# A sparse transformer block on one core: expert tiles of 256 rows, and the last stage shared between three engines

## The chip, the cores and the metric

One core of one Trainium2 chip. The time is device microseconds of one execution of the whole program; the times of before are the median and the extremes of three runs, and one more execution was taken with a profile.

## What is computed

Input x has 4 sequences of 1024 rows of 256 numbers, fp32.

```
x = x + layernorm(latent_attention(layernorm(x)))        # 16 heads, causal, latent width 32, rotary
n = layernorm(x)
h = layernorm(n + attention(n) @ w_o) * g1 + b1          # 16 heads, causal
probs = softmax(h @ wg)                                  # 8 experts; the best two, weights renormalised
y[e] = gelu(h @ w1[e] + bb1[e]) @ w2[e] + bb2[e]         # 256 -> 1024 -> 256
moe = sum over the two chosen experts of weight * y[e]
x = x + layernorm(layernorm(h + moe) * g2 + b2)
```

4096 rows with two experts each are 8192 expert rows.

## The kernel before

The program runs stage after stage: weights composed, latent projections, first attention, projections between, second attention, `after_attentions` (h and the router's logits), `route` (the place of each row in a list sorted by expert, and the expert of each tile), `scatter_and_split` (rows scattered to DRAM by their place; weights split in an fp16 and a bf16 part, kept in SBUF), `experts` and `combine`. Each stage is a block in which every engine has its own instruction list; engines meet by semaphores, and a block ends when all are done.

`experts` works on tiles of 128 sorted rows. Each expert's rows are padded to whole tiles, so the number of tiles is fixed at the worst case, 2 x 32 + 8 = 72, and all are computed; the expert is read from a table into a register. A tile is loaded, turned by TensorE (`turn`, L1197, two transposes), split in high and low parts on the way out of PSUM by ScalarE (L1259) and VectorE (L1294). `first_product` (L1210) has the weights as stationary and the turned rows as moving operand: 8 blocks of 128 hidden units, six matmuls each, 128 columns. ScalarE takes each block through the gelu (L1269), VectorE splits the result (L1303, L1305), and `second_product` (L1224) has the hidden rows as stationary and w2 as moving operand, 8 blocks of three matmuls with 256 columns. VectorE adds the bias (L1312) and SyncE's queue stores the tile. The tensors of the hidden tile (`ps_h`, `act_f`, `ah`, `al`) exist twice, for even and odd tiles. TensorE's order, in a loop whose pass covers two tiles, is turn, first product of one tile, second product of the tile before, and so on alternating.

`combine` gathers, for each of the 4096 rows, the two expert rows by indirect DMAs that GpSimd issues (L1374, 64 of 128 rows), in 8 chunks of 4 tiles of 128 rows. VectorE does all the arithmetic on a chunk: the weighted sums (L1425, L1429), mean and variance (L1455, L1460), normalisation (L1467), gain and shift (L1435, L1437), again statistics and normalisation, and the addition of x (L1474). ScalarE has only the square roots (L1410), TensorE nothing. VectorE's list is a loop whose step has the first norm of a new chunk beside the second norm of the chunk before. SyncE loads all of h and x1 at the start and stores the results.

Zeros are written to the sorted rows' tensor in 8 transfers during the second attention (`attention`, L1573, L1683), its size following the number of tiles.

## Time and profile before

| what | value |
|---|---|
| median of 3 runs (lowest, highest) | 2517.69 us (2515.7, 2521.44) |
| the profiled execution | 2516.39 us |
| its span | 2514.7 us |
| TensorE matmul busy | 1999.8 us, 80% |
| TensorE weight loads busy | 1295.3 us, 52% |
| VectorE busy | 1548.0 us, 62% |
| ScalarE busy | 1056.8 us, 42% |
| GpSimd busy | 394.6 us, 16% |

Busy time is a share of the whole span, over stages with different limits. The expert stage lies about between 1890 and 2381 us, the last stage from 2384 us to the end. In the rows further down PE is TensorE, PEld its weight loads, DVE VectorE, ACT ScalarE, POOL GpSimd, SP SyncE; a matmul's own duration includes its way through the array, so successive matmuls overlap, and their pitch is read from their starts.

### The profile page before, as it was taken

How to read it: one execution, taken by the hardware profiler on the slowest of the kernel's cores; microseconds unless marked ns; L12 is line 12 of the kernel's file. 1: busy time of each engine (PE TensorE's matmuls, PEld its weight loads, DVE VectorE, ACT ScalarE, POOL GpSimd, SP SyncE). 2: the span in 40 equal slices, each digit the busy share in tenths (PEclk: the TensorE clock that was granted, in tenths of full speed). 3: DMA queues.
4: the chain of work that ended last, by engine and by line, in shares of the span. 5: the costliest groups of instructions: out<-in, count | busy, mean ns of one | idle time of the engine just before them, and what ended most of it. 6: DMA issues, size and time to landing. Idle time of an engine off the chain costs nothing. (4 is left out here: it accounts for less than half of the span.)

```text
span 2514.7 us, 43821 instructions
## 1 busy us (share of the span) xinstructions
PE 1999.8 (80%) x13288; PEld 1295.3 (52%) x13289; DVE 1548.0 (62%) x4509; ACT 1056.8 (42%) x2514; POOL 394.6 (16%) x469
## 2 busy tenths in 40 slices
PE   5888579999999879449999999976009999999800
PEld 3444245555555456225555555555007778788600
DVE  3888567777877345148777777446434444444379
ACT  0112126666666623106666666721224334333300
POOL 0000001111111144011111111100670000000072
PEclk9999859999999989759999999987559999999955
DMA  2555575555555056565555444032671111111172
GB/s 112 168 170 163 156 150 113 111 113 113 111 113 103 12 186 216 181 133 133 156 156 157 138 117 119 11 113 92 230 255 41 38 40 39 38 38 39 52 238 75
DMA packets 227671, 297.80 MB, mean 118 GB/s; under 512 B 90784, under 2 KB 168608, under 8 KB 226000
## 3 DMA queue, kind: packets, MB, share of 16 engines
q1 hardware_dynamic: 217168, 263.43, 38.1%
q0 software_dynamic: 8064, 26.42, 3.0%
q10 hardware_dynamic: 2304, 6.29, 1.2%
q8 instruction: 66, 1.08, 0.2%
q14 instruction: 69, 0.57, 0.1%
HBM read 183.65 MB, written 111.15 MB: 117 GB/s over the span
## 5 line engine op out<-in xcount | busy, mean ns | idle before, releaser
L1769 ACT ACTIVATE a_p<-a_st 128x512 f32<-128x512 f32 (+3 forms) x1536 | 680.6, 495 | 399.4 <-PE a_st L1804 385.5
L1698 DVE CUSTOM_DVE_ANT_0 a_kept<-a_r,mask 128x128 f32<-128x128 f32 (+3 forms) x1024 | 455.2, 485 | 146.8 <-PE a_r L1786 146.7
L1804 PE MATMUL a_st<-a_q,a_k 98*128 98x512 f32 (+3 forms) x1536 | 525.8, 383 | 17.7 <-DMA a_q<-a_mrow 6.2
L1786 PE MATMUL a_r<-a_k,a_q 96*128 96x512 f32 (+3 forms) x1536 | 453.8, 374 | 106.8 <-DMA a_k<-k_high 98.2
L1804 PEld LDWEIGHTS a_st<-a_q,a_k 98*128 98x128 f32 x1536 | 282.6, 189 | 238.5 <-ACT a_p L1769 176.2
L1786 PEld LDWEIGHTS a_r<-a_k,a_q 96*128 96x128 f32 x1536 | 292.2, 199 | 186.3 <-DMA a_k<-k_high 99.0
L1701 DVE TENSOR_REDUCE a_mx<-a_r 128x1 f32<-128x512 f32 x512 | 329.2, 685 | 84.4 <-PE a_r L1786 80.3
L1823 PE MATMUL a_o<-a_p,a_v 128*32 128x512 f32 (+3 forms) x3072 | 338.0, 513 | 0.0
L1680 POOL TENSOR_SCALAR_AFFINE_SELECT a_p<-a_p 128x512 f32<-128x512 f32 x256 | 162.3, 634 | 947.0 <-ACT a_p L1769 947.0
L1210 PE MATMUL ex_h<-ex_xh,w_high 128*128 128x128 f16 x1152 | 247.0, 226 | 0.2
L1210 PE MATMUL ex_h<-ex_xl,w_high 128*128 128x128 bf16 x1152 | 239.8, 220 | 0.0
L1210 PE MATMUL ex_h<-ex_xh,w_low 128*128 128x128 f16 x1152 | 239.4, 219 | 0.0
L1269 ACT ACTIVATE ex_gelu<-ex_h,bb 128x128 f32<-128x128 f32 x576 | 164.6, 369 | 157.6 <-PE ex_h L1210 157.6
L1303 DVE CAST ex_ah<-ex_gelu 128x512 f16<-128x512 f32 x144 | 61.5, 427 | 206.5 <-ACT ex_gelu L1269 206.5
L1224 PE MATMUL ex_y<-w_high,ex_ah 128*128 x576 | 157.1, 273 | 0.3
L1224 PE MATMUL ex_y<-w_low,ex_ah 128*128 x576 | 156.9, 272 | 0.0
L1224 PE MATMUL ex_y<-w_high,ex_al 128*128 x576 | 156.9, 272 | 0.0
L1374 POOL DMA_INDIRECT co_y<-expert_rows,place x64 | 65.1, 1018 | 523.4 <-PEq L1365 504.2
L1210 PEld LDWEIGHTS ex_h<-ex_xh,w_high 128*128 x1152 | 111.3, 97 | 54.2 <-issue 2.9
L1197 PE MATMUL ex_x<-constants,ex_xc 128*128 128x128 f32 x144 | 29.8, 289 | 134.5 <-DMA ex_xc<-sorted_rows 129.5
L1823 PEld LDWEIGHTS a_o<-a_p,a_v 128*32 128x32 f32 x3072 | 83.5, 147 | 86.1 <-issue 60.5
L480 PE MATMUL lp_pair<-lp_xT,w_latent 128*128 128x512 f32 x256 | 115.5, 599 | 0.7 <-ACT lp_xT L431 0.7
(179 smaller groups left out, 2347.3 us busy)
## 6 DMA issues: line engine op xcount, KB each, us to landing
a_q<-q_high SPq DMA_DIRECT2D x240, 128.0 KB, 3.4
a_k<-k_high SPq DMA_DIRECT2D x240, 128.0 KB, 3.6
sw<-w_dram SPq DMA_DIRECT2D x16, 1024.0 KB
a_k<-k_low SPq DMA_DIRECT2D x120, 128.0 KB, 3.7
a_q<-q_low SPq DMA_DIRECT2D x120, 128.0 KB, 3.8
sorted_rows<-a_zeros POOLq DMA_DIRECT2D x8, 1152.0 KB, 6.0
ex_xc<-sorted_rows SPq DMA_DIRECT2D x72, 128.0 KB, 2.0
expert_rows<-ex_yc SPq DMA_DIRECT2D x72, 128.0 KB, 1.7
```

The costliest lines, as they stand in the source:

```text
L480: last = nc.tensor.matmul(ps_pair[r % 2][e][:, :], wlat[:, cc, w, e, g, :], xT[:, half, cc, :], start=(cc == 0), stop=(cc == CC - 1))
L1210: last = nc.tensor.matmul(ps_h[par][half][:, f, :], w1s[w][:, bass.ds(e, 1), cc, fc * P:(fc + 1) * P].rearrange("p a f -> p (a f)"), a[:, ...
L1224: last = nc.tensor.matmul(ps_y[par][:, :], a[:, par, fc, :], w2s[w][:, bass.ds(e, 1), fc, :].rearrange("p a n -> p (a n)"), start=(fc == 0 ...
L1269: nc.scalar.activation(act_f[:, par, fc, :], ps_h[par][half][:, f, :], ACT.Gelu_apprx_tanh, bias=bb1[:, bass.ds(e, 1), fc:fc + 1].rearrang ...
L1374: nc.gpsimd.indirect_dma_start(y[:, ck * NT + j, e, :], None, ys, bass.IndirectOffsetOnAxis(place[:, e, ck * NT + j:ck * NT + j + 1], 0)). ...
L1680: nc.gpsimd.affine_select(out=corner, in_=corner, compare_op=ALU.is_ge, fill=0.0, base=0, pattern=[[0, GROUP], [1, P]], channel_multiplier ...
L1698: nc.vector.tensor_tensor_reduce(kept[:, n % BANKS, 0:width], scores, mask[:, 512 - width:512], 1.0, 3 * MASKED, ALU.add, ALU.max, best).t ...
L1701: nc.vector.tensor_reduce(best, scores, AX.X, ALU.max).then_inc(r_free, 1)
L1769: nc.scalar.activation(prob[:, h, u % KEPT, 0:width], ps_st[s % 3][:, 0:width], ACT.Exp, scale=scale / copies).then_inc(p_ready, 1)
L1786: return nc.tensor.matmul(ps[e][:, 0:width], part_of(0, g, h, 0, depth)[:, qt * P:(qt + 1) * P], part_of(1, g, h, 0, depth)[:, k0 * P:k0 * ...
L1804: nc.tensor.matmul(ps_st[s % 3][:, 0:width], part_of(1, g, h, 0, depth + 2)[:, j * P:(j + 1) * P], part_of(0, g, h, 0, depth + 2)[:, q0:q0 ...
L1823: last = nc.tensor.matmul(ps_o[32 * h:32 * h + 32, 512 - width:512], vh[:, g % SETS, j, :, h], prob[:, h, u % KEPT, 0:width], start=(j == ...
```

## The change

Expert tiles have R = 256 rows: 2 x 32 x 128 / 256 + 8 = 40 tiles. The first product's moving operand has 256 columns; the second product runs twice 24 matmuls, once for each half of the rows, and waits for both halves of the split. `ps_h` and `act_f` exist once for all tiles (one buffer for each half of the hidden units), since PSUM would not hold two; the waits on `gelu_ready` and `al_ready` name the tile before instead of the one before that. Loads, stores, casts, gelus and bias are twice as wide and 40 instead of 72 times as many. `route` rounds to 256 rows.

In `combine` ScalarE builds, for each 128 rows and each of the two experts, a 128 x 128 diagonal matrix of the weights; TensorE adds up h (times the identity) and the two gathered rows (times their diagonals) in PSUM, fp32. VectorE takes the statistics from PSUM and computes reciprocal deviation and shift; ScalarE applies both norms as scale and bias; gain, shift and the last addition stay on VectorE. All lists of the stage are unrolled over the 8 chunks, and SyncE loads h and x1 four chunks ahead instead of all at once.

The removed lines of `combine` are those printed above; the diff shows its new ones.

```diff
@@ -24,7 +24,8 @@
 NT = CH // P
 KB = T // P
 TT = B * T // P
-TILES = 2 * TT + E
+R = 2 * P
+TILES = 2 * TT * P // R + E
 EPS = 1e-5
 MASKED = -1e30

...
-            link(nc.vector.tensor_scalar(total[:, :], upto[:, TT - 1], float(P - 1), None, ALU.add))
+            link(nc.vector.tensor_scalar(total[:, :], upto[:, TT - 1], float(R - 1), None, ALU.add))
-            link(nc.vector.tensor_single_scalar(shifted[:, :], tiles_i[:, :], 7, ALU.logical_shift_right))
+            link(nc.vector.tensor_single_scalar(shifted[:, :], tiles_i[:, :], R.bit_length() - 1, ALU.logical_shift_right))
...
@@ -1124,24 +1125,25 @@

     FC = F // P
     HALF = FC // 2
-    ps_x = t.psum("ex_x", [P, CC, P])
-    ps_h = [[t.psum(f"ex_h{n}{k}", [P, HALF, P]) for k in range(2)] for n in range(2)]
-    ps_y = [t.psum(f"ex_y{n}", [P, C]) for n in range(2)]
-    xc = t.sbuf("ex_xc", [P, 2, C])
-    xh = t.sbuf("ex_xh", [P, 2, CC, P], FP16)
-    xl = t.sbuf("ex_xl", [P, 2, CC, P], BF16)
-    act_f = t.sbuf("ex_gelu", [P, 2, FC, P])
-    ah = t.sbuf("ex_ah", [P, 2, FC, P], FP16)
-    al = t.sbuf("ex_al", [P, 2, FC, P], BF16)
-    yc = t.sbuf("ex_yc", [P, 2, C])
+    SUB = R // P
+    ps_x = t.psum("ex_x", [P, CC, R])
+    ps_h = [t.psum(f"ex_h{k}", [P, HALF, R]) for k in range(2)]
+    ps_y = [t.psum(f"ex_y{n}", [P, SUB, C]) for n in range(2)]
+    xc = t.sbuf("ex_xc", [P, 2, SUB, C])
+    xh = t.sbuf("ex_xh", [P, 2, CC, R], FP16)
+    xl = t.sbuf("ex_xl", [P, 2, CC, R], BF16)
+    act_f = t.sbuf("ex_gelu", [P, 2, HALF, R])
+    ah = t.sbuf("ex_ah", [P, 2, FC, R], FP16)
+    al = t.sbuf("ex_al", [P, 2, FC, R], BF16)
+    yc = t.sbuf("ex_yc", [P, 2, SUB, C])
     bb1, bb2 = bb
     ident = const(cst, "ident")
     x_in, y_left = ([t.sem(f"ex_{n}{k}") for k in range(2)] for n in ("x_in", "y_left"))
     turned, xh_ready, xl_ready, h_ready, gelu_ready, ah_ready, al_ready, y_ready, y_used = (
         t.sem("ex_" + n) for n in ("turned", "xh_ready", "xl_ready", "h_ready", "gelu_ready", "ah_ready", "al_ready", "y_ready", "y_used"))
-    xst = xs.rearrange("(i p) c -> i p c", p=P)
-    yst = ys.rearrange("(i p) c -> i p c", p=P)
-    row = lambda a: a.rearrange("a p c -> p (a c)")
+    xst = xs.rearrange("(i s p) c -> i p s c", s=SUB, p=P)
+    yst = ys.rearrange("(i s p) c -> i p s c", s=SUB, p=P)
+    row = lambda a: a.rearrange("a p s c -> p (a s) c")
     PAIRS = TILES // 2

     def over_pairs(eng, step):
@@ -1194,7 +1196,8 @@
                 if not first:
                     pe.wait_ge(xl_ready, i)
                 for cc in range(CC):
-                    last = nc.tensor.transpose(ps_x[:, cc, :], xc[:, par, cc * P:(cc + 1) * P], ident)
+                    for s in range(SUB):
+                        last = nc.tensor.transpose(ps_x[:, cc, s * P:(s + 1) * P], xc[:, par, s, cc * P:(cc + 1) * P], ident)
                 last.then_inc(turned, 1)

             def first_product(k, par, e, first):
@@ -1202,12 +1205,12 @@
                 pe.wait_ge(xl_ready, i + 1)
                 for half in range(2):
                     if not first:
-                        pe.wait_ge(gelu_ready, FC * (i - 2) + HALF * (half + 1))
+                        pe.wait_ge(gelu_ready, FC * (i - 1) + HALF * (half + 1))
                     for f in range(HALF):
                         fc = half * HALF + f
                         terms = [(w, a, cc) for cc in range(CC) for w, a in ((0, xh), (0, xl), (1, xh))]
                         for n, (w, a, cc) in enumerate(terms):
-                            last = nc.tensor.matmul(ps_h[par][half][:, f, :],
+                            last = nc.tensor.matmul(ps_h[half][:, f, :],
                                                     w1s[w][:, bass.ds(e, 1), cc, fc * P:(fc + 1) * P].rearrange("p a f -> p (a f)"),
                                                     a[:, par, cc, :], start=(n == 0), stop=(n == len(terms) - 1))
                     last.then_inc(h_ready, 1)
@@ -1216,12 +1219,11 @@
                 i = 2 * k + par
                 if not first:
                     pe.wait_ge(y_used, i - 1)
-                for half in range(2):
-                    pe.wait_ge(al_ready, 2 * i + half + 1)
-                    for f in range(HALF):
-                        fc = half * HALF + f
-                        for n, (w, a) in enumerate(((0, ah), (0, al), (1, ah))):
-                            last = nc.tensor.matmul(ps_y[par][:, :], a[:, par, fc, :],
+                pe.wait_ge(al_ready, 2 * (i + 1))
+                for s in range(SUB):
+                    for fc in range(FC):
+                        for n, (w, a) in enumerate(((0, ah), (1, ah), (0, al))):
+                            last = nc.tensor.matmul(ps_y[par][:, s, :], a[:, par, fc, s * P:(s + 1) * P],
                                                     w2s[w][:, bass.ds(e, 1), fc, :].rearrange("p a n -> p (a n)"),
                                                     start=(fc == 0 and n == 0), stop=(fc == FC - 1 and n == 2))
                 last.then_inc(y_ready, 1)
...
@@ -1231,7 +1233,7 @@
-            first_product(0, 1, e[1], True)
+            first_product(0, 1, e[1], False)
...
@@ -1263,10 +1265,10 @@
-                        act.wait_ge(al_ready, 2 * (i - 2) + half + 1)
+                        act.wait_ge(al_ready, 2 * (i - 1) + half + 1)
-                        nc.scalar.activation(act_f[:, par, fc, :], ps_h[par][half][:, f, :], ACT.Gelu_apprx_tanh,
+                        nc.scalar.activation(act_f[:, half, f, :], ps_h[half][:, f, :], ACT.Gelu_apprx_tanh,
@@ -1274,7 +1276,7 @@
-            gelu(0, 1, e[1], True)
+            gelu(0, 1, e[1], False)
...
@@ -1300,16 +1302,16 @@
-                    nc.vector.tensor_copy(ah[:, par, part], act_f[:, par, part]).then_inc(ah_ready, 1)
+                    nc.vector.tensor_copy(ah[:, par, part], act_f[:, half]).then_inc(ah_ready, 1)
-                    nc.vector.tensor_tensor(al[:, par, part], act_f[:, par, part], ah[:, par, part], ALU.subtract).then_inc(al_ready, 1)
+                    nc.vector.tensor_tensor(al[:, par, part], act_f[:, half], ah[:, par, part], ALU.subtract).then_inc(al_ready, 1)
-                nc.vector.tensor_tensor(yc[:, par], ps_y[par][:, :], bb2[:, bass.ds(e, 1), :].rearrange("p a n -> p (a n)"),
+                nc.vector.tensor_tensor(yc[:, par], ps_y[par][:, :, :], bb2[:, bass.ds(e, 1), :].to_broadcast([P, SUB, C]),
...
@@ -1338,29 +1340,32 @@

 def combine(nc, t, cst, weight, place, ys, h, x1, out):

+    ps_s = [[t.psum(f"co_ps{n}{k}", [P, 2, C]) for k in range(2)] for n in range(2)]
...
@@ -1376,104 +1381,137 @@

         @block.sync
         def _(sp):
+            def load(ck):
                 for src, dst, arrived in ((h, hc, h_in[ck % 2]), (x1, xc, x_in[ck % 2])):
                     if ck >= 2:
                         sp.wait_ge(arrived, 16 * (ck // 2))
                     sp.dma_start(dst[:, ck * NT:(ck + 1) * NT, :], tiles(src)[ck]).then_inc(arrived, 16)
+
+            for ck in range(4):
+                load(ck)
+            for ck in range(chunks):
+                if ck + 4 < chunks:
+                    load(ck + 4)
+                sp.wait_ge(ready, ck + 1)
+                sp.dma_start(tiles(out)[ck], result[:, ck % 2]).then_inc(left[ck % 2], 16)
+            for k in range(2):
+                sp.wait_ge(left[k], 16 * B)
+
+        @block.tensor
+        def _(pe):
+            for ck in range(chunks):
+                pe.wait_ge(h_in[ck % 2], 16 * (ck // 2 + 1))
+                pe.wait_ge(diag_ready, 2 * NT * (ck + 1))
+                pe.wait_ge(y_in[ck % 2], 16 * 2 * NT * (ck // 2 + 1))
+                if ck >= 2:
+                    pe.wait_ge(n_ready, NT * (ck - 1))
+                for j in range(NT):
+                    into = ps_s[ck % 2][j // 2][:, j % 2, :]
+                    nc.tensor.matmul(into, ident, hc[:, ck * NT + j, :], start=True, stop=False)
+                    for e in range(2):
+                        last = nc.tensor.matmul(into, diag[:, ck % 2, j, e, :], y[:, ck * NT + j, e, :], start=False, stop=(e == 1))
+                    last.then_inc(sum_ready, 1)

         @block.scalar
         def _(act):
+            def spread_weights(ck):
+                if ck >= 2:
+                    act.wait_ge(sum_ready, NT * (ck - 1))
+                for j in range(NT):
+                    for e in range(2):
+                        nc.scalar.activation(diag[:, ck % 2, j, e, :], ident, ACT.Copy, scale=weight[:, ck * NT + j, e:e + 1]).then_inc(diag_ready, 1)
+
+            def deviation(ck, which):
+                act.wait_ge(var_ready[which], NT * (ck + 1))
+                nc.scalar.activation(std[:, ck % 2, which, :], mv[:, ck % 2, which, :, 1], ACT.Sqrt, bias=eps).then_inc(std_ready[which], 1)
+
+            def normalise(ck, which, src, dst, done):
+                k = ck % 2
+                act.wait_ge(shift_ready[which], ck + 1)
+                for j in range(NT):
+                    nc.scalar.activation(dst[:, j], src(j), ACT.Identity, bias=shift[:, k, which, j:j + 1],
+                                         scale=rstd[:, k, which, j:j + 1]).then_inc(done, 1)
+
+            def first_norm(ck):
+                k = ck % 2
+                if ck >= 2:
+                    act.wait_ge(gained_ready, ck - 1)
+                normalise(ck, SUM, lambda j: ps_s[k][j // 2][:, j % 2, :], norm1[:, k], n_ready)
+
+            def last_norm(ck):
+                k = ck % 2
+                if ck >= 2:
+                    act.wait_ge(ready, ck - 1)
+                normalise(ck, LAST, lambda j: v[:, k, j], vn[:, k], vn_ready)
+
+            spread_weights(0)
+            spread_weights(1)
+            deviation(0, SUM)
+            first_norm(0)
+            for ck in range(chunks):
+                if ck + 1 < chunks:
+                    deviation(ck + 1, SUM)
+                deviation(ck, LAST)
+                if ck + 1 < chunks:
+                    first_norm(ck + 1)
+                if ck + 2 < chunks:
+                    spread_weights(ck + 2)
+                last_norm(ck)

         @block.vector
         def _(dve):
+            def variance(ck, which, src):
+                k = ck % 2
+                for j in range(NT):
+                    if which == SUM:
+                        dve.wait_ge(sum_ready, NT * ck + 2 * (j // 2 + 1))
+                    nc.vector.bn_stats(stats[:, k, which, j], src(j)).then_inc(stats_done[which], 1)
+                dve.wait_ge(stats_done[which], NT * (ck + 1))
+                for j in range(NT):
+                    nc.vector.bn_aggr(mv[:, k, which, j], stats[:, k, which, j]).then_inc(var_ready[which], 1)
+
+            def scale_and_shift(ck, which):
+
+                k = ck % 2
+                dve.wait_ge(std_ready[which], ck + 1)
+                nc.vector.reciprocal(rstd[:, k, which, :], std[:, k, which, :]).then_inc(rstd_ready[which], 1)
+                dve.wait_ge(rstd_ready[which], ck + 1)
+                nc.vector.scalar_tensor_tensor(out=shift[:, k, which, :], in0=mv[:, k, which, :, 0], scalar=-1.0, in1=rstd[:, k, which, :],
+                                               op0=ALU.mult, op1=ALU.mult).then_inc(shift_ready[which], 1)
+
+            def apply_gain(ck):
+                k = ck % 2
+                dve.wait_ge(n_ready, NT * (ck + 1))
+                if ck > 0:
+                    dve.wait_ge(v_ready, ck)
+                nc.vector.tensor_tensor(gained[:, :, :], norm1[:, k], over_tiles(const(cst, "g2")), ALU.mult).then_inc(gained_ready, 1)
                 dve.wait_ge(gained_ready, ck + 1)
+                if ck >= 2:
+                    dve.wait_ge(vn_ready, NT * (ck - 1))
+                nc.vector.tensor_tensor(v[:, k], gained[:, :, :], over_tiles(const(cst, "b2")), ALU.add).then_inc(v_ready, 1)
+                dve.wait_ge(v_ready, ck + 1)
+                variance(ck, LAST, lambda j: v[:, k, j])
+
+            def finish(ck):
+                k = ck % 2
+                dve.wait_ge(vn_ready, NT * (ck + 1))
+                dve.wait_ge(x_in[k], 16 * (ck // 2 + 1))
+                if ck >= 2:
+                    dve.wait_ge(left[k], 16 * (ck // 2))
+                nc.vector.tensor_tensor(result[:, k], xc[:, ck * NT:(ck + 1) * NT, :], vn[:, k], ALU.add).then_inc(ready, 1)
+
+            variance(0, SUM, lambda j: ps_s[0][j // 2][:, j % 2, :])
+            scale_and_shift(0, SUM)
+            for ck in range(chunks):
+                if ck + 1 < chunks:
+                    variance(ck + 1, SUM, lambda j: ps_s[(ck + 1) % 2][j // 2][:, j % 2, :])
+                apply_gain(ck)
+                if ck + 1 < chunks:
+                    scale_and_shift(ck + 1, SUM)
+                scale_and_shift(ck, LAST)
+                if ck > 0:
+                    finish(ck - 1)
+            finish(chunks - 1)


 GROUP = 4
...
@@ -1570,7 +1608,7 @@
-        zeros = t.sbuf(f"{name}_zeros", [P, TILES * C // FILLS])
+        zeros = t.sbuf(f"{name}_zeros", [P, TILES * R * C // P // FILLS])
@@ -1872,7 +1910,7 @@
-    xs, ys = (internal(n, [TILES * P, C]) for n in ("sorted_rows", "expert_rows"))
+    xs, ys = (internal(n, [TILES * R, C]) for n in ("sorted_rows", "expert_rows"))
```

## Rows read from the trace of the kernel before

**Rows 1.** Windows; columns: stretch, length, busy us (instructions) by engine, clock, DMA
```profile
1900.00:2380.00 480.00, 475.45 (x5217) 384.00 (x5215) 217.67 (x423) 186.46 (x632) 0.00 (x0) 1.00 0.12 38
...
2440.00:2460.00 20.00, 0.00 (x0) 0.00 (x0) 19.13 (x64) 1.19 (x4) 15.73 (x15) 0.50 0.42 123
...
2480.00:2500.00 20.00, 0.00 (x0) 0.00 (x0) 19.40 (x63) 1.19 (x4) 0.00 (x0) 0.50 0.08 27
```

**Rows 2.** Timeline of TensorE, one expert tile; columns: start us, us
```profile
2106.26 0.38 PE L1197 MATMUL ex_x<-constants,ex_xc 128*128 128x128 f32 x2
...
2106.48 0.22 PE L1210 MATMUL ex_h<-ex_xh,w_high 128*128 128x128 f16 x1
...
2109.92 0.27 PE L1224 MATMUL ex_y<-w_high,ex_ah 128*128 x1
...
2112.43 0.27 PE L1224 MATMUL ex_y<-w_low,ex_ah 128*128 x1
...
2113.19 0.23 PE L1210 MATMUL ex_h<-ex_xh,w_high 128*128 128x128 f16 x1
```

**Rows 3.** Groups by line; columns: shapes xcount, busy us, mean ns, idle
```profile
L1224 PEld LDWEIGHTS ex_y<-w_high,ex_al 128*128 128x128 bf16 x576 | 56.3, 98 | 5.7
...
L1269 ACT ACTIVATE ex_gelu<-ex_h,bb 128x128 f32<-128x128 f32 x576 | 164.6, 369 | 157.6 <-PE ex_h L1210 157.6
...
L1259 ACT CAST ex_xh<-ex_x 128x256 f16<-128x256 f32 x72 | 26.9, 373 | 147.5 <-PE ex_x L1197 147.5
...
L1305 DVE TENSOR_TENSOR ex_al<-ex_gelu,ex_ah 128x512 bf16<-128x512 f32 x144 | 99.7, 693 | 5.0
...
L1303 DVE CAST ex_ah<-ex_gelu 128x512 f16<-128x512 f32 x144 | 61.5, 427 | 206.5 <-ACT ex_gelu L1269 206.5
```

**Rows 4.** Groups by line, ScalarE in the attentions and in the latent projections
```profile
L1769 ACT ACTIVATE a_p<-a_st 128x256 f32<-128x256 f32 x256 | 83.2, 402 | 26.6 <-PE a_st L1804 26.6
...
L425 ACT ACT_TABLE_LOAD x1 | 1.3, 1283 | 33.6 <-PEq L222 33.6
```

**Rows 5.** Transfers, 1950 to 2350 us: queue, then issues, KB, us to landing
```profile
q1 hardware_dynamic: 16992, 15.47, 12.4%
...
ex_xc<-sorted_rows SPq DMA_DIRECT2D x59, 128.0 KB, 2.0
```

**Rows 6.** Tile co_y: ns min/median/max, first and last start; timeline of the last
```profile
L1374 POOL DMA_INDIRECT co_y<-expert_rows,place x64: 942/948/1628, 2384.3 to 2467.0; - x64
...
2466.98 1.63 POOL L1374 DMA_INDIRECT co_y<-expert_rows,place  x1 [0.30 <-issue]
```

**Rows 7.** The chain that ended last, in order of time
```profile
2476.77 0.11 DVE co_part L1425
...
2490.27 1.68 DVE co_part L1425 x4
...
2491.97 1.67 DVE co_sum L1429 x4
...
2501.07 1.31 DVE co_vn L1467 x4
...
2502.39 1.22 DVE co_result L1474
...
2503.62 1.15 DVE co_gained L1435
...
2506.05 1.41 DVE co_stats L1455 x4
...
2507.91 0.31 ACT co_std L1410
...
2509.87 1.23 DVE co_result L1474
```

**Rows 8.** Timeline of TensorE, fp32 products with 256 columns; two records for one matmul
```profile
1677.82 3.73 PE L933 MATMUL af_y<-constants,af_oT 128*128 128x256 f32 x16 [0.73 <-ACT af_oT L898]
...
1687.08 5.48 PE L933 MATMUL af_y<-constants,af_oT 128*128 128x256 f32 x12 [0.75 <-ACT af_oT L898]
```

More of the change, by code:

```diff
@@ L1046, in _ @@
             link(nc.vector.tensor_tensor(loc[:, :, :], loc[:, :, :], ps[:, 0], ALU.add))
[L1047 removed]
+            link(nc.vector.scalar_tensor_tensor(out=loc[:, :, :], in0=ends[:, 0:E].unsqueeze(1).to_broadcast([P, TT, E]), scalar=float(R),
                                                 in1=loc[:, :, :], op0=ALU.mult, op1=ALU.add))
@@ L1378, in _ @@
         def _(sp):
-            for ck in range(chunks):
+            def load(ck):
                 for src, dst, arrived in ((h, hc, h_in[ck % 2]), (x1, xc, x_in[ck % 2])):
@@ L1384, in _ @@
                     sp.dma_start(dst[:, ck * NT:(ck + 1) * NT, :], tiles(src)[ck]).then_inc(arrived, 16)
-            with sp.Fori(0, B) as b:
-                for half in range(2):
-                    sp.wait_ge(ready, 2 * b + half + 1)
-                    sp.dma_start(one(tiles(out)[bass.ds(2 * b + half, 1)]), result[:, half]).then_inc(left[half], 16)
-            for half in range(2):
-                sp.wait_ge(left[half], 16 * B)
-        def over_steps(eng, step):
-            step(None, (0, 0))
-            step((0, 0), (0, 1))
-            step((0, 1), (1, 0))
-            with eng.Fori(1, B - 1) as b:
-                step((b, 0), (b, 1))
-                step((b, 1), (b + 1, 0))
-            step((B - 1, 0), (B - 1, 1))
-            step((B - 1, 1), None)
+            for ck in range(4):
+                load(ck)
@@ L1424, in sum_up @@
                 for j in range(NT):
-                    nc.vector.scalar_tensor_tensor(out=part[:, j], in0=row(j, 0), scalar=share(j, 0), in1=h_row(j),
-                                                   op0=ALU.mult, op1=ALU.add).then_inc(part_ready, 1)
-                dve.wait_ge(part_ready, NT * (ck + 1))
+                    if which == SUM:
+                        dve.wait_ge(sum_ready, NT * ck + 2 * (j // 2 + 1))
+                    nc.vector.bn_stats(stats[:, k, which, j], src(j)).then_inc(stats_done[which], 1)
```

86 lines of the change are left out of this document (15 added, 71 removed).

## Prediction

> **What bounds the kernel now.** First the windows by stage, for the engine that is busy where the diff cuts [rows 1]. In the expert stage TensorE is busy 475.45 of 480 us at full clock (1.00, 2.4 GHz), VectorE 45%, ScalarE 39%: TensorE is the bound. In the last stage the queue that gathers rows (POOL) and VectorE are both nearly full until the gathers end (15.73 and 19.13 of 20 us), and then VectorE alone (19.40 of 20). Second, the timeline of TensorE in the expert stage [rows 2], for what one tile costs. Third, the chain of waits [rows 7]: after the last gather it is VectorE from instruction to instruction, to the end. So TensorE's time for a tile and VectorE's backlog behind the gathers set the two stages; the attentions before them are not touched.
>
> **Experts on 256 rows.** One tile has 2 transposes, 48 matmuls of the first product and 24 of the second, 74 records. 5217 records in 480 us [rows 1] are 70.5 tiles, 6.81 us each, and 72 tiles take 490.3 us. In one tile [rows 2] the second product, whose moving operand has 256 columns, goes from 2109.92 to 2112.43 in 23 steps, 0.109 us a matmul. The turn takes 0.22 us (2106.26 to 2106.48) and, at the head of the loop, 0.65 us (2112.54 to 2113.19), 0.43 more. The pair of tiles of one pass then leaves 13.62 - 48 x 0.109 - 0.87 = 7.5 us for 96 matmuls of the first product, 0.078 us each; the fastest tile has 3.44 / 48 = 0.072. These have 128 columns, so what they cost is not their columns alone: twice the columns should cost less than twice the time.
>
> The change makes 40 tiles of 256 rows: 80 tiles' worth of rows, 11% more. The second product keeps its form: 48 matmuls a tile. The first has 48 a tile as before, now with 256 columns. I take the pitch of the second product for them, 0.109, as dtype, columns and weight load (98 ns [rows 3]) are the same; the bounds are 0.078 (columns cost nothing) and 0.156 (all of it doubles). A pass of two tiles: 192 x 0.109 = 20.9 us, and turns with four transposes, 0.44 + 0.87 = 1.3 us; 22.3 us, 20 passes 445 us. That is 45 us less. The first tile fills the pipe more slowly (two more transposes, a cast and a subtraction twice as wide, cold matmuls twice as long) and the last bias and store are twice as large: about 2 us. **Term: -43 us**, from -38 to -48 with the pitch between 0.107 and 0.111 and the turns.
>
> Could a wait take its place? The hidden tile is now held once, so the first product of a tile needs the gelu of the tile before to have left it. Between the two stand the other tile's second product, 48 x 0.109 = 5.2 us, and four gelus of 256 columns take 4 x 0.40 = 1.6 us (the exponential of that width [rows 4]). The second product now waits for both halves of the split: 1.6 us of gelu, a cast and a subtraction twice those of 0.427 and 0.693 us [rows 3], 3.9 us in all, under the next tile's first product, 5.2 us. ScalarE needs some 8 x 0.40 + 0.6 (a cast twice as wide as that of 0.373 us [rows 3], at most 0.75) = 3.9 us a tile and VectorE 2 x 480 x 0.45 / 70.5 = 6.2 us of 11.1. All is covered; if a cover were gone it would cost at most the difference, 0.1 to 1 us a tile, 4 to 40 us. Loads of 256 rows are issued a whole pass ahead (22 us against a landing of 2.0 us [rows 5]). Zeros written during the second attention grow by 11%, beside work of that stage, and the routing gets a little less to do: both counted as nothing (within 1 us).
>
> The page "TensorE: Matmul & The Clock Gate" of the Trainium skill, section "Back-to-back issue gap", gives 81 ns sustained for 128 columns and 131 for 512, which would put 256 columns near 98 ns. The first figure agrees with the 0.078 here; for 256 columns the trace has 0.109, and the row decides.
>
> **The last stage.** 64 gathers run from 2384.3 to the last start at 2466.98 [rows 6], 1.31 us apart, 10.5 us a chunk; they stay. The last takes 1.63 us to issue and then about 2.5 to land (a landing of 2.0 us in rows 5 is for plain rows), so its data is there at about 2471. VectorE ends at 2511.1 [rows 7], 40 us later, since a chunk takes it 13.5 us (2476.77 to 2490.27). The change takes from VectorE per chunk the sums, 1.68 + 1.67, and eight normalisations, 2 x 1.31, and adds two short shifts, some 0.3: 13.5 - 6.0 + 0.3 = 7.8 us, under 10.5. ScalarE gets eight diagonals of 128 x 128 (at most 0.37 each, as a gelu [rows 3]), eight normalisations at 0.40 and two roots at 0.3, 6.8 us, also under 10.5. Whether copy, identity and root share a function table is seen in the latent projections, where they alternate and one load of 1.3 us is shown [rows 4]: no reload is counted. TensorE gets 12 fp32 matmuls of 256 columns, 24 records. 16 records took 3.73 us at the higher clock and 12 took 5.48 at the lower [rows 8]: 0.22 and 0.45 us each, so 5.3 or 10.7 us a chunk. The granted clock is 0.50 in the stage now because TensorE idles there, and it will work in bursts; I take 8 us, midway. With these the gathers set the pace, and the backlog is gone.
>
> After the last landing: the sums 8.0; statistics of the last two rows and aggregates 1.15; gain, shift and statistics of the chunk before, which VectorE has queued ahead (2503.62 to 2507.91), 4.3; scale and shift 0.4; four normalisations on ScalarE beside the result of an earlier chunk 1.7; gain, shift, statistics of the last chunk 4.3; root, reciprocal, shift and hand-overs 1.0; last normalisations 1.7; result 1.2. Together 23.8 us against 40: **term -16 us**, from -19 (TensorE at 5.3) to -10 (sums at 10.7 from the first chunk on, which falls behind the gathers by a few us, and 3 us more hand-overs).
>
> **Sum.** The profiled execution took 2516.39 us, 2514.7 of it the span; the median of the runs is 2517.69, 1.3 more. 2516.4 - 43 - 16 = 2457 us. Its own range, from the ends of the two terms, is 2449 to 2468, a little wider for what is counted as nothing.
>
> **Rivals.**
> 1. *The last stage gains nothing.* A chunk now passes from TensorE to VectorE, ScalarE and back, twice. If the waits add 5.7 us to VectorE's 7.8, a chunk costs 13.5 as before: 2516.4 - 43 = 2473 us. For it: VectorE takes its instructions in order, and two of its waits are for ScalarE. Against: the steps of three chunks are interleaved, so each wait has another chunk's work before it. Chance 8%.
> 2. *The first product goes faster than 0.109.* If the pitch came out midway between 0.078 and 0.109, 1920 matmuls save another 30 us: 2427 us. That is what the page's sustained figures, above, amount to. Against it stand all second products [rows 2]. Chance 4%.
> 3. *Slower: the pass of the loop no longer stays in TensorE's instruction store.* The body grows from 148 to 200 matmuls, each with its weight load, and would be fetched again at each of 18 returns. Two fetches that wait for each other, at a landing of 2.0 us [rows 5], are 4 us, 72 in all: 2529 us. It decides from 59 / 18 = 3.3 us a return. Against: between 1950 and 2350 us the only queue with traffic is that of data [rows 5], so today's body is not fetched again. Chance 4%. The page "Runtime: NRT & Kernel Launch", section "Instruction fetch mechanics", says that a branch to code outside the fetched window forces a fetch before execution goes on; here the loops show none so far.
> 4. *Slower: the pitch doubles with the columns.* At 0.156 the first product is no cheaper per row and the 11% of added rows stay: 1920 x 0.047 = 90 us more, 2547. It decides from a pitch of 0.109 + 59 / 1920 = 0.140. Chance 2%.
> 5. *A cover fails in the expert stage*, 1 us a tile: 2497 us. Chance 2%.
>
> **How the numbers follow.** The forecast has 80%. The range is 2442 to 2474: it holds the forecast's own range with room for uncounted items, and reaches just over rival 1; outside are rivals 2 to 5 and the tails, under 2 in 10. A measurement here can tell 0.2%, 5 us, from no change. Faster are the forecast and rivals 1, 2 and 5, 93% after 1% is left for a mixture that ends near zero; slower are rivals 3 and 4, 6%.
>
> **What would show it.** Right: in the profile after, matmuls of the first product start 0.109 us apart, TensorE is busy 99% of a stage of about 448 us with clock 1.00, and no instruction queue has traffic in it; gathers still take 83 us, VectorE is idle between chunks, and about 24 us lie between the last landing and the last result. Wrong: gaps of TensorE before the first or second product that end on ScalarE or VectorE (rival 5), idle time at the loop's head with instruction transfers (rival 3), a pitch other than 0.109 (2, 4), or a last chunk whose chain waits on TensorE for more than 11 us (rival 1).

## The result

The changed kernel takes 2496.93 us, median of 4 runs (2493.53 to 2502.40); the kernel before 2518.12 (2515.70 to 2521.44). The ratio is 0.9917, with the 95% interval [0.9896, 0.9938]. It is faster, but by 21 us and not by 60: 2457 was forecast, and 2497 lies outside the stated range. The two profiled executions took 2516.39 and 2493.53 us, 22.9 apart, and it is these that are compared below.

The first view is again the windows, of the changed kernel; the columns are those of [rows 1] (busy us of PE, PEld, DVE, ACT and POOL, clock, DMA share, GB/s):

```profile
1900.00:2320.00 420.00, 419.83 (x3846) 377.82 (x3845) 202.02 (x232) 145.05 (x352) 0.00 (x0) 1.00 0.15 46
...
2440.00:2460.00 20.00, 6.97 (x24) 5.58 (x24) 10.57 (x29) 6.81 (x18) 0.00 (x0) 0.69 0.08 27
```

The expert stage is as forecast. A tile of 256 rows has 100 records of TensorE, so 3846 of them in 420 us are 10.92 us a tile, and TensorE is never idle. The second row answers to the rows 2440 and 2480 of [rows 1]: there VectorE was full, and here no engine is. TensorE, VectorE and ScalarE work 7.0, 10.6 and 6.8 of 20 us, and the gathers are over. The last stage is waiting, not working.

Landmarks of the two kernels: the first turn of TensorE at 1889.3 and 1891.5 us, the first gather at 2384.3 and 2337.1, the end of the span at 2514.7 and 2491.7.

| stretch | before | after | difference |
|---|---|---|---|
| up to the first turn | 1889.3 | 1891.5 | +2.2 |
| expert stage, first turn to first gather | 495.0 | 445.6 | -49.4 |
| last stage, first gather to end | 130.4 | 154.6 | **+24.2** |

The last stage was to give 16 us and took 24. Which wait it is stands in the chain of waits of the changed kernel (start us, us, what), which from about 2386 us on shows one pattern again and again, with a long "issue" before each chunk's sums:

```profile
2430.85 1.19 PE co_ps L1410 x2
2432.04 1.71 PE co_ps L1412 x4
...
2436.99 0.86 PE co_ps L1412 x4
2437.85 10.14 issue
2447.99 1.19 PE co_ps L1410 x2
...
2454.96 10.14 issue
2465.10 1.19 PE co_ps L1410 x2
```

17.1 us from chunk to chunk, against 13.5 before [rows 7] and 10.5 for a chunk's gathers. The chain names no releaser for the 10.14 us, so the timeline of the same stretch is read for all engines (start us, us, engine, line; in brackets idle time before and its releaser):

```profile
2437.89 0.76 DVE L1468 BATCH_NORM_STATS2 co_stats<-co_ps 128x6 f32<-128x256 f32 x2 [1.83 <-PE co_ps L1412]
...
2438.98 1.20 DVE L1487 TENSOR_TENSOR co_gained<-co_norm,constants 128x1024 f32<-128x1024 f32 x1
2440.21 1.22 DVE L1491 TENSOR_TENSOR co_v<-co_gained,constants 128x1024 f32<-128x1024 f32 x1
2441.47 1.41 DVE L1468 BATCH_NORM_STATS2 co_stats<-co_v 128x6 f32<-128x256 f32 x4
...
2443.39 0.16 DVE L1479 SCALAR_TENSOR_TENSOR co_shift<-co_mv,co_rstd 128x4 f32<-128x4 f32 x1
2443.64 1.93 ACT L1432 ACTIVATE co_norm<-co_ps,co_shift,co_rstd 128x256 f32<-128x256 f32 x4
2445.45 2.44 ACT L1422 ACTIVATE co_diag<-constants,weight 128x128 f32<-128x128 f32 x8
2447.79 2.07 ACT L1432 ACTIVATE co_vn<-co_v,co_shift,co_rstd 128x256 f32<-128x256 f32 x4
2447.99 1.19 PE L1410 MATMUL co_ps<-co_h,constants 128*128 128x256 f32 x2 [10.14 <-issue]
```

TensorE starts 0.1 us after ScalarE's eighth diagonal has ended (2447.89). It is a ring: a chain of waits that comes back to where it began, one chunk later, so that its length is the pace. The sums of a chunk take 7.0 us, their last statistics 1.1, gain, shift and statistics of the chunk before 4.3, reciprocal and shift 0.35, the first norm on ScalarE 1.8, the diagonals of the next chunk 2.4, the hand-over 0.1: 17.1 us. The diagonals of chunk n+2 need nothing of all this: they depend on the router's weights and on a buffer that the sums of chunk n have left. They are late because `spread_weights(ck + 2)` stands behind `first_norm(ck + 1)` in ScalarE's list, and TensorE waits for them (`diag_ready`) before it touches a chunk.

### The profile page after: what moved, and what is told of

It is laid out like the page before. It is cut to its first block and busy times, and to the rows that moved or that the text cites. A ratio compares the mean times of both kernels' runs of the same rounds, so it can differ in the third digit from the quotient of the medians.

```text
span 2491.7 us, 38044 instructions
## 1 busy us (share of the span) xinstructions
PE 2013.8 (81%) x12152; PEld 1344.4 (54%) x12153; DVE 1491.4 (60%) x4189; ACT 1063.8 (43%) x2354; POOL 391.5 (16%) x469
## 5 line engine op out<-in xcount | busy, mean ns | idle before, releaser
L1271 ACT ACTIVATE ex_gelu<-ex_h,bb 128x256 f32<-128x256 f32 x320 | 125.2, 474 | 126.0 <-PE ex_h L1213 126.0
L1213 PE MATMUL ex_h<-ex_xh,w_high 128*128 128x256 f16 x640 | 175.2, 274 | 0.2 <-issue 0.2
L1213 PE MATMUL ex_h<-ex_xl,w_high 128*128 128x256 bf16 x640 | 175.2, 274 | 0.0
L1213 PE MATMUL ex_h<-ex_xh,w_low 128*128 128x256 f16 x640 | 175.1, 274 | 0.0
L1226 PE MATMUL ex_y<-w_high,ex_al 128*128 x640 | 174.4, 273 | 0.0
L1226 PE MATMUL ex_y<-w_high,ex_ah 128*128 x640 | 174.4, 273 | 0.0
L1226 PE MATMUL ex_y<-w_low,ex_ah 128*128 x640 | 174.4, 273 | 0.0
L1305 DVE CAST ex_ah<-ex_gelu 128x1024 f16<-128x1024 f32 x80 | 55.5, 694 | 145.3 <-ACT ex_gelu L1271 145.3
L1101 POOL DMA_INDIRECT sorted_rows<-sc_rows,place x64 | 85.3, 1332 | 149.3 <-DMA sc_rows<-h_rows 130.4
```

The lines of the kernel that those rows point to most:

```text
L1213: last = nc.tensor.matmul(ps_h[half][:, f, :], w1s[w][:, bass.ds(e, 1), cc, fc * P:(fc + 1) * P].rearrange("p a f -> p (a f)"), a[:, par, ...
L1226: last = nc.tensor.matmul(ps_y[par][:, s, :], a[:, par, fc, s * P:(s + 1) * P], w2s[w][:, bass.ds(e, 1), fc, :].rearrange("p a n -> p (a n)"),
L1271: nc.scalar.activation(act_f[:, half, f, :], ps_h[half][:, f, :], ACT.Gelu_apprx_tanh, bias=bb1[:, bass.ds(e, 1), fc:fc + 1].rearrange("p ...
```

## Experiments: the ring

**The edit that the theory asks for (diag_early).** In ScalarE's list of the last stage:

```diff
             for ck in range(chunks):
+                if ck + 2 < chunks:
+                    spread_weights(ck + 2)
                 if ck + 1 < chunks:
                     deviation(ck + 1, SUM)
                 deviation(ck, LAST)
                 if ck + 1 < chunks:
                     first_norm(ck + 1)
-                if ck + 2 < chunks:
-                    spread_weights(ck + 2)
                 last_norm(ck)
```

> The changed kernel, with one edit: in ScalarE's list of the last stage the diagonals of chunk n+2 are built at the head of the step n instead of behind the first norm of chunk n+1. Theory A (a ring through the order of ScalarE's list: sums of a chunk 6.9 us, statistics 1.2, gain and statistics of the chunk before 4.3, first norm 1.9, diagonals of the next chunk 2.4, then the next sums, 17.1 us a chunk against 10.5 for its gathers): the ring is cut, the gathers set the pace again, the last stage falls from 154.6 to about 115 us and the time from 2494 to about 2455 us (median about 2458). Theory B (TensorE's sums at the lower clock and the hand-overs between three engines cost what they cost; the diagonals only stand beside them): only their 2.4 us a chunk go, 14.7 us a chunk, about 2477 us.

Measured: 2450.98 us, median of 4 runs (2443.30 to 2456.18), ratio to the kernel before 0.9736 [0.9706, 0.9767]; a second time, on another chip, 2456.99 (2446.99 to 2461.09), ratio 0.9745 [0.9716, 0.9774]. Theory A gave about 2455 and B 2477. In its profiled execution (2456.18 us) the last stage goes from 2339.4 to 2454.5: 115.1 us, against 154.6. The list of waits over that stage (engine line, what it waited for: us in total, times, longest) has these rows for TensorE:

```profile
PE co_ps L1410 <- DMA co_y<-expert_rows,place: 28.6, 5, 19.1
...
PE co_ps L1410 <- ACT co_norm L1432: 6.9, 1, 6.9
PE co_ps L1410 <- ACT co_diag L1422: 6.2, 1, 6.2
```

and in the changed kernel the first and the last of these lines and the unnamed gap were

```profile
PE co_ps L1410 <- issue: 50.7, 5, 10.1
PE co_ps L1410 <- DMA co_y<-expert_rows,place: 21.3, 2, 19.1
...
PE co_ps L1410 <- ACT co_diag L1422: 10.1, 1, 10.1
```

The five gaps of 10.1 us without a releaser are gone, and TensorE now mostly waits for the gathers. The stage's chain is gathers, then the tail. The two waits that are put down to ScalarE need care. The 6.9 us (before the sixth chunk) can't be one: the norm that TensorE needs there, that of the fourth chunk, was done at 2398.5 us, ten before TensorE starts at 2408.4, the diagonals at 2402.8, and the load of h had been issued at 2385.2; what was missing was a gather. The 6.2 us (before the fourth chunk) and 2.0 us without a releaser before the last one end 0.2 and 0.1 us behind the eighth diagonal, so in these two places ScalarE's list may still have set the time. In the profile of the second set (2457.54 us) TensorE waits for gathers alone, seven times and 41.9 us in all, and the stage takes 114.9 us.

**The dose (diag_last).** If one more piece of ScalarE's list in front of the diagonals costs its own length in every chunk, the place in the list is the cause:

```diff
-                if ck + 2 < chunks:
-                    spread_weights(ck + 2)
                 last_norm(ck)
+                if ck + 2 < chunks:
+                    spread_weights(ck + 2)
```

> The changed kernel with the diagonals of chunk n+2 built behind the last norm of chunk n, so one more piece of ScalarE's list, 2.07 us, stands in front of them. Theory A (the ring through ScalarE's list): a chunk takes 17.1 + 2.0 = 19.1 us, and the time is some 12 us above the changed kernel, about 2506 us; TensorE's gap before a chunk grows from 10.1 to 12.1 us. If the diagonals' place did not matter, the period stays at 17.1 us.

Measured: 2510.22 us in one run, and in its chain of waits

```profile
2427.34 12.11 issue
2447.79 12.10 issue
```

The gap grew by 1.97 us, the length of the last norm. The period grew by 3.4, to 20.45 us, more than the 2.0 foretold, since TensorE's sums took 8.3 us instead of 7.0: from 2439.5 us on, their granted clock was 0.52 for 6.1 us, and then 1.00, where the bursts of the changed kernel have the lower clock for about 3 us. The next experiment shows more of this. The last stage took 173.4 us against 154.6.

**TensorE's share of the ring (no_h_late).** The products of h with the identity were taken away; h is left out of the weighted sums:

```diff
-                    nc.tensor.matmul(into, ident, hc[:, ck * NT + j, :], start=True, stop=False)
```

> The changed kernel without the product of h with the identity, so h is left out of the weighted sums: 4 of 12 fp32 matmuls a chunk less, diagonals where the change has them. Theory A: the sums are in the ring, a chunk gets shorter by what 4 matmuls take, about 2.3 us, 14.8 us, and 7 chunks save 16 us: about 2478 us. If the gathers or VectorE alone set the pace: no more than 2 us less than the changed kernel's 2494.

Measured: 2491.69 us in one run, so by the whole time the expectation (2478) failed. The whole time hides a part of it. This execution reached its first gather 6.1 us later than the changed kernel's profile did (2343.2 against 2337.1), and from there the last stage took 146.5 us, against 154.6: 8.1 us less, half of the 16 foretold and clearly more than the 2 us of the other theory. In its chain of waits the gap is again 10.14 us, and the sums behind it are of different lengths:

```profile
2389.96 10.14 issue
2400.11 5.09 PE co_ps L1411 x16
...
2448.08 6.69 PE co_ps L1411 x16
```

The five bursts of sums behind such a gap took 5.1, 6.0, 6.5, 6.7 and 5.1 us, 5.9 in the mean; those of the changed kernel took 7.2, 7.1, 7.0, 7.0 and 7.0. So the period is the gap and the sums, which is what a ring through both asks for. But a third of the matmuls gone made the sums only 1.2 us shorter in the mean, not 2.3. The windows of one period, of the changed kernel and of this one, say why for that period (busy us of PE first, granted clock third from the end):

```profile
2430.80:2448.00 17.20, 7.01 (x25) 5.65 (x25) 7.76 (x23) 6.87 (x19) 0.00 (x0) 0.70 0.31 95
```

```profile
2431.50:2448.10 16.60, 6.46 (x17) 4.92 (x17) 7.76 (x23) 6.81 (x19) 0.00 (x0) 0.60 0.31 98
```

24 records in 7.0 us are 0.29 each, 16 in 6.5 are 0.40. A record of this form takes 0.22 us at the higher clock and 0.45 at the lower [rows 8]. After 10 us of idling TensorE begins its burst at 1.2 GHz and ends it at 2.4: in the chain above four records take 1.71 us near the start of a burst and 0.86 at its end, and the granted clock is 0.50 from 2430.85 to 2433.7 us and 1.00 from 2435.0 to 2437.85. The shorter burst had 0.50 up to 2436.0, 4.5 of its 6.5 us, and 0.71 over the rest: its clock rose later, and the work saved was work that would have run at the higher one. In the other bursts of 16 records the clock rose earlier or later, and why is not known. In the forecast the sums were taken at 8 us, between 5.3 and 10.7, and that held.

**The two parts of the change alone.** First the new experts with the old last stage, then the old experts with the new last stage.

> The experts on tiles of 256 rows of the changed kernel, with the last stage of the kernel before. If the two parts of the change are independent, the expert stage gives its whole gain and the last stage takes its 130 us again: 2518 - 47 = 2471 us, faster than the changed kernel by 24. If the smaller expert stage had moved some cost into the last one (rows stored later, gathers slower), it would be 2480 or more.

> Experts on tiles of 128 rows as before, with the last stage of the changed kernel. Both parts independent: 2518 + 24 = 2542 us, slower than before. If the new last stage is slow only behind the 256-row tiles: about 2500 us or less.

Measured: 2470.41 us (2467.45 to 2477.96), ratio 0.9830 [0.9799, 0.9861], and 2538.29 us (2530.46 to 2542.41), ratio 1.0090 [1.0057, 1.0123]. Against 2517.14 of the kernel before, measured beside them, that is -46.7 and +21.2 us. Their sum, -25.5, agrees with the -21 of both within what the runs scatter (some 10 us from lowest to highest). The parts are independent: a good change and a harmful one were measured as one mild gain. Behind tiles of 128 rows the ring is there too, with gaps of 10.14 us in the chain.

## Experiments: the tail, and what is left in the last stage

With the ring cut, two edits for the tail behind the last gather. The first (shift_first):

```diff
                 if ck + 1 < chunks:
                     variance(ck + 1, SUM, ...)
+                if ck + 1 < chunks:
+                    scale_and_shift(ck + 1, SUM)
                 apply_gain(ck)
-                if ck + 1 < chunks:
-                    scale_and_shift(ck + 1, SUM)
                 scale_and_shift(ck, LAST)
```

with ScalarE's `first_norm(ck + 1)` ahead of `deviation(ck, LAST)` to match.

> diag_early with one more exchange: VectorE computes scale and shift of the new chunk before gain and shift of the old one, and ScalarE applies the new chunk's norm before it takes the root for the old one. In the tail, 4.3 us of gain and statistics of chunk 6 then stand beside the first norm of chunk 7 (1.9 us) instead of in front of it. Theory: the gathers set the pace and only the tail after them counts: 2 us less than diag_early, 2449 us or so, hardly to be told by the clock but seen in the chain. If the first norm waits longer elsewhere (VectorE now waits for ScalarE's root, 0.4 us, in every chunk) and VectorE set the pace, it is 3 us slower.

The second (halves), on top of it, counts the gathers of a chunk in two semaphores, and TensorE waits for the second only before its third block:

```diff
-                pe.wait_ge(y_in[ck % 2], 16 * 2 * NT * (ck // 2 + 1))
...
                 for j in range(NT):
+                    if j % 2 == 0:
+                        pe.wait_ge(y_in[ck % 2][j // 2], 16 * NT * (ck // 2 + 1))
```

> shift_first, with the gathers of a chunk counted in two halves, so that TensorE starts on the first two tiles of 128 rows when four gathers of the chunk have landed. Theory (after the ring the tail counts, and in it the sums behind the last landing, 7 to 8 us): half of the sums are done before the last gather lands, 3 to 4 us less than shift_first, about 2445 us. Rival: TensorE's bursts get shorter and more of them run at the lower clock, which gives the 3 to 4 us back: no difference to shift_first.

Measured: 2455.54 us (2451.37 to 2467.19) and 2450.27 us (2442.81 to 2458.01); diag_early had 2450.98 on another chip. To compare diag_early and halves on one chip:

> diag_early again, in five rounds beside the other version on the same chip, to tell the two apart. 2451 us.

> The version with gathers counted by halves and the shift first, again in five rounds beside diag_early. Theory: both edits shorten only the tail behind the last gather, by 2 and some 3 us: 2446 us, 5 less than diag_early. If TensorE's clock or the waits give it back: no difference.

Measured: 2456.99 us (2446.99 to 2461.09) and 2451.64 us (2447.65 to 2455.58), ratios 0.9745 [0.9716, 0.9774] and 0.9731 [0.9702, 0.9761]. The difference of 5.4 us is the one foretold, but the intervals overlap for the most part, so the times do not show it; that the first edit alone gains anything is not shown either. From the first gather to the end of the span the profiled executions took 115.1 and 114.9 us (diag_early, in its two sets), 111.3 (shift_first), and 109.4 and 108.7 (halves). There the 6 us between diag_early and halves are seen twice, with 0.2 and 0.7 us between executions of one kernel; the 111.3 is a single execution.

## Experiments: why the first product was slow

The gain of the expert stage rested on a row whose cause was not known: 0.078 us a matmul with 128 columns. The trace of the kernel before holds a first hint. The product that begins at 2106.48 us [rows 2] starts its first 24 matmuls 0.056 us apart, and then goes over to another pace:

```profile
2107.71 0.22 PE L1210 MATMUL ex_h<-ex_xl,w_high 128*128 128x128 bf16 x1
2107.76 0.22 PE L1210 MATMUL ex_h<-ex_xh,w_low 128*128 128x128 f16 x1
2107.89 0.23 PE L1210 MATMUL ex_h<-ex_xh,w_high 128*128 128x128 f16 x1
2107.96 0.22 PE L1210 MATMUL ex_h<-ex_xl,w_high 128*128 128x128 bf16 x1
```

From here on, and in all of the product behind the loop's head, three matmuls take some 0.24 us, 0.08 each, with a step of 0.12 us before every third. So 0.078 is the mean of two paces, and it looks as if something runs ahead, is used up, and then sets the slower one. The weight loads are alike at both paces (95 to 98 ns).

To find it, the kernel before was given fixed weights (fixed_w: expert 0 for every tile, so the choice of the expert is left out):

```diff
-                                                    w1s[w][:, bass.ds(e, 1), cc, fc * P:(fc + 1) * P].rearrange("p a f -> p (a f)"),
+                                                    w1s[w][:, 0, cc, fc * P:(fc + 1) * P],
```

and the same for w2s.

> The kernel before (128 rows a tile), but every tile uses the weights of expert 0, at an address fixed when the program is built; the choice of the weights by a register is left out, all else stays. It asks what the 0.078 us a matmul of the first product with 128 columns are made of. Theory: TensorE's sequencer, which computes addresses between the matmuls (FUSED_REGOPS, 46 ns each in the trace), and whose lag is also the 0.43 us gap at the head of the loop. Then the first product goes at 0.056 us, 96 matmuls of a pass save 2.1 us, 36 passes 76 us, and with the gap at the loop's head gone up to 90: 2430 to 2441 us. Rival: the weight load, 0.098 us long and only partly hidden, sets 0.078: the stage and the time stay, 2517 us.

Measured: 2430.82 us, two runs (2427.89 and 2433.75), ratio 0.9648 [0.9626, 0.9669]. In its timeline of TensorE, first a turn, then the last matmuls of the first product, the first of the second and the next turn:

```profile
2096.76 0.38 PE L1197 MATMUL ex_x<-constants,ex_xc 128*128 128x128 f32 x2
...
2099.55 0.22 PE L1210 MATMUL ex_h<-ex_xl,w_high 128*128 128x128 bf16 x1
2099.60 0.22 PE L1210 MATMUL ex_h<-ex_xh,w_low 128*128 128x128 f16 x1
2099.66 0.27 PE L1224 MATMUL ex_y<-w_high,ex_ah 128*128 128x256 f16 x1
...
2102.28 0.38 PE L1197 MATMUL ex_x<-constants,ex_xc 128*128 128x128 f32 x2
```

A tile takes 5.52 us instead of 6.81, the first product goes at 0.056 us a matmul, and the gap at the head of the loop is gone. The weight load, which is as long as before (98 ns), is not the limit; the computing of addresses from the expert's register is. In the kernel before, the line of the first product has besides its matmuls, between 2113.1 and 2117 us:

```profile
L1210 PEldq FUSED_REGOPS  x16: 46/46/51, 2113.1 to 2116.8; - x16
...
L1210 PEldq ALU_OP  x16: 32/32/36, 2113.2 to 2116.9; - x16
```

one of each for three matmuls, as the steps above are, on the queue that also issues the weight loads. The same edit on diag_early (fixed_w_256):

> diag_early (256 rows a tile) with the weights of expert 0 for every tile, at fixed addresses. Theory: with 256 columns a matmul keeps the array for 0.109 us, longer than the sequencer needs for a matmul and its address (0.078), so taking the addresses away gains nothing: the stage's 441 us and the time stay at diag_early's, about 2451 us. Rival: address computations also cost something at 256 columns (a few us a pass): 2440 or less.

Measured: 2446.93 us (2445.53 and 2448.33), against 2456.99 (2446.99 to 2461.09) and 2450.98 in the two sets of diag_early. The window of its expert stage is that of the changed kernel to 0.1 us and two records:

```profile
1900.00:2320.00 420.00, 419.93 (x3848) 377.90 (x3846) 202.81 (x234) 144.34 (x351) 0.00 (x0) 1.00 0.15 46
```

With 256 columns the addresses are computed wholly beside the array's work. The few us by which the time lies lower do not come from this stage: from its first turn to the first gather the profile has 446.3 us, diag_early's two have 445.0 and 446.4, but it starts at 1888.5 us and they at 1894.4 and 1894.5.

The last run (woven) tried to use this with 128-row tiles: first product of one tile and second product of the tile before woven block by block in TensorE's list, so that the 24 slow matmuls cover the addresses of the 48 fast ones; the last stage is diag_early's. The diff is against the changed kernel, whose waits and buffers for 256 rows are taken back as well.

```diff
-                first_product(k, 1, e[1], False)
-                second_product(k, 0, e[0], False)
+                both_products(k, 1, e[1], False, k, 0, e[0], False)    # 6 matmuls of the one, 3 of the other, 8 times
```

> Tiles of 128 rows as before, with diag_early's last stage, and in TensorE's list the first product of a tile and the second product of the tile before are woven block by block (six matmuls of 128 columns, then three of 256) instead of one product after the other. Arithmetic as before. Theory (the sequencer needs about 0.078 us for a matmul and its address and lags in the first product, while in the second the array, at 0.109, is the slower one and the sequencer gets only a queue's length ahead): woven, a tile costs the larger of the two sums: array 48 x 0.056 + 24 x 0.109 = 5.3, sequencer 72 x 0.078 = 5.6, with the turn 5.9 instead of 6.81 us, 72 tiles save some 60 us, the last stage 15: about 2442 us. Rival: the order does not matter, only the columns of a matmul do, or waits for the split of the tile before now stand in the middle of a block and eat it: 6.8 us a tile, about 2503 us.

Measured: 2511.84 us, 11 runs (2503.72 to 2527.83), ratio 0.9968 [0.9945, 0.9991]. It does not pay, and the rival's time is nearer. Its timeline has both halves of the reason:

```profile
2102.07 0.22 PE L1242 MATMUL ex_h<-ex_xh,w_high 128*128 128x128 f16 x1
...
2102.80 0.22 PE L1242 MATMUL ex_h<-ex_xh,w_high 128*128 128x128 f16 x1
...
2103.53 0.22 PE L1242 MATMUL ex_h<-ex_xh,w_high 128*128 128x128 f16 x1
...
2104.15 0.27 PE L1250 MATMUL ex_y<-w_low,ex_ah 128*128 x1
2105.13 0.44 PE L1197 MATMUL ex_x<-constants,ex_xc 128*128 128x128 f32 x2 [0.71 <-issue]
```

Where it runs freely, nine matmuls take 0.73 us, 5.8 us for eight blocks, about what the theory gave. But before the turn TensorE is idle for 0.71 us, and over 100 us it is busy 95.03 where it was busy 99.0; with 1071 records in them a tile takes 6.9 us. From the first turn to the first gather it needs 508.3 us, 13.3 more than the kernel before, and only the shorter last stage (111.9 us) makes the whole a little faster. The other engines' lists were left as they are, with the low part of the next tile's rows behind the bias of this one, and the splits are wanted earlier than before. That these orders cost the rest was not tried.

## Why the prediction was wrong

- **What bounds the kernel.** Right for both stages of the kernel before: the expert stage followed TensorE, and the last stage, once the ring was cut, took 115.1 us, where the forecast asks for 130.4 - 16 = 114.4.
- **Experts, -43 us.** Right: -49.4 in the profiles from first turn to first gather, and -46.7 in the runs of the part alone. The start of the stage is 2.2 us later in the profile after; with tiles of 256 rows it lies between 1888.5 and 1897.4 in ten profiles, so 2.2 us say little. The pitch of the first product is 0.109, a turn costs 0.43 us for four transposes, no gelu or split is waited for, no instruction traffic in the loop. A gelu of 256 columns took 0.47 us and not 0.40, which the cover bore. The term was some 6 us short because the 0.43 us at the head of the loop, priced as fixed, was the sequencer's lag: it left with the lag, 20 x 0.43 = 8.6 us. Filling and emptying the pipe took back 2 us more than counted. And 0.078 us was read as what such a matmul costs, where the row has 0.056 and 0.08 in turn.
- The page "TensorE: Matmul & The Clock Gate" of the Trainium skill, section "Back-to-back issue gap", gives 81 ns a matmul sustained for 128 columns, set by weight load and matmul together, and some 56 ns for an isolated one. The 78 ns here looked like the first figure and were something else: with fixed addresses the trace has 56 ns in a sustained stream, with a weight load of 98 ns for each matmul, so here it does not agree with the page, and the measurement decides. The prediction's estimate from this page for 256 columns, 98 ns, amounts to 2436 us by its own sum, and not to the 2427 of rival 2, beside which it put the page; the trace has 109 ns.
- **Last stage, -16 us: wrong, +24.2.** The step that failed is "ScalarE gets eight diagonals ..., 6.8 us, also under 10.5 ... With these the gathers set the pace". The busy time was right (6.8 of 17.1 us), but of the diagonals only the length was counted and not who waits for them nor what stands in front of them in ScalarE's list. `pe.wait_ge(diag_ready, ...)` is a wait that the change adds. Followed back, it leads over `first_norm(ck + 1)`, `scale_and_shift(ck + 1, SUM)` and `apply_gain(ck)` to the sums of chunk ck + 1, which is a ring, and its length was to be had from the prediction's own rows: sums 8.0, statistics 1.15, gain and statistics 4.3, shift 0.4, norm 1.6, diagonals 3.0, 18.4 us against 17.1 measured. So the last sums of the changed kernel start at 2465.1 us, 48.0 us after the start of the last gather, where the prediction had 4.1.
- **Rival 1** named the right stage and the right kind of cost, but priced it at no gain at most. It argued that each wait has another chunk's work in front of it. This work is what made the ring long.
- **The tail, 23.8 us from the last landing.** Its length was right: from the start of the last sums to the last result it is 23.2 us in the changed kernel (2465.1 to 2488.3) and 23.4 in diag_early (2427.7 to 2451.0). What stands before it was not: even in diag_early the last sums start 6.1 us after the start of the last gather (2421.6), and whether its landing or the eighth diagonal (2427.6) came last is not known.
- **Sum.** -43 - 16 = -59 forecast, -49.4 + 2.2 + 24.2 = -23.0 measured. The forecast's 2457 is the time of the version with the diagonals' two lines moved (2451 and 2457 in its two sets).

## What to carry to other kernels

When work moves to another engine, busy time per step says only what the pace could be. For every wait that the change adds, walk back through the list of the engine that is waited for, until you reach your own start or leave the loop: if you come back to the start, the sum along the way is the pace. Work that depends on nothing recent (here the diagonals) belongs in front of what must wait. And a change of two parts is measured in two parts: here 21 us of harm stood inside 47 us of gain.

## What the runs showed of the hardware

A matmul of this kernel whose weights are addressed through a register costs the sequencer more than the array when it has 128 columns, 0.078 us in the mean against 0.056, and no time that is seen when it has 256. It cost the kernel before some 90 us (2520.52 against 2430.82), more than all else in this study, and it shows in the trace only as a step before every third matmul, unexplained "issue" gaps (0.4 us at the head of each pass) and register operations of 32 and 46 ns. The tiles of 256 rows win by hiding it, at the price of 11% more rows.

After 10 us of idling TensorE runs its next burst at first at the lower clock (0.50 granted, 1.2 GHz): 24 fp32 records took 7.0 to 7.2 us, and 16 took 5.1 to 6.7; behind gaps of 12.1 us 24 took 8.3. Taking a third of the work out of such a burst gained 1.2 us in the mean, half of what its records cost at the mean pace.
